# A transformer block with latent attention on eight cores: other order of the first loads, two constant-row fills by transfer, wider fillers

**Trace summary.** How to read it: one execution, slowest core, us unless ns; L and a number is a source line. 1 busy time by engine, 2 the same in 40 slices (tenths; PEclk the granted TensorE clock), 3 DMA queues, 4 the chain that set the end, 5 groups by cost and what they waited for, 6 DMA issues and landing times.

```text
span 143.7 us, 3271 instructions; the slowest of 8 cores (141.2 to 143.7 us)
## 1 busy us (share of the span) xinstructions
PE 120.6 (84%) x1210; PEld 95.1 (66%) x1210; DVE 89.8 (63%) x360; ACT 56.1 (39%) x120; POOL 47.8 (33%) x45
## 2 busy tenths in 40 slices
PE   7589896799697998989989965899996999995880
PEld 2156593777465685876876962798884889684750
DVE  6647439329797989959968759635876014665023
ACT  2101235153241665464465551235445465421111
POOL 8491643945829176364372005000001000111000
PEclk9999999779999999999999998579999999999555
DMA  3993058846796764538138308000000000000002
GB/s 101 215 318 116 2 178 222 281 137 140 218 213 188 175 193 153 115 146 193 33 146 215 143 14 219 3 5 0 2 7 0 7 0 7 0 0 0 5 0 73
DMA packets 8032, 15.03 MB, mean 105 GB/s; under 512 B 784, under 2 KB 1488, under 8 KB 8016
## 3 DMA queue, kind: packets, MB, share of 16 engines
q1 hardware_dynamic: 7440, 13.27, 32.5%
q10 hardware_dynamic: 576, 1.55, 4.3%
HBM read 10.30 MB, written 4.46 MB: 103 GB/s over the span
## 4 chain that ended last, share of the span: by engine, by line
PE 58%; DVE 25%; issue 5%; ACT 5%; DMA 5%; SPq 0%; DVEq 0%
PE psM L755 17%; PE psB L755 12%; PE psY L755 9%; PE psA L755 7%; DVE psA L503 7%; DMA W<-w 5%; PE psG L755 3%; PE psG L903 3%; DVE nmp L512 2%; DVE Qn L494 2%; PE psB L903 2%; DVE xn L612 2%; ACT Qn L360 2%; DVE bm L503 1%; PE psM L765 1%
## 5 line engine op out<-in xcount | busy, mean ns | idle before, releaser
L503 DVE CUSTOM_DVE_ANT_0 psA<-psA,causal_a 128x256 f32<-128x256 f32 x64 | 35.5, 569 | 12.8 <-PE psA L755 12.5
L378 ACT ACTIVATE P<-psB 128x512 f32<-128x512 f32 x40 | 23.8, 597 | 23.1 <-PE psB L755 22.9
L755 PE MATMUL psA<-Kst,Qst 96*128 96x256 f32 x64 | 25.4, 427 | 6.8 <-DVE bm L503 6.6
L755 PE MATMUL psB<-Qst,Kst 98*128 98x256 f32 (+3 forms) x128 | 24.2, 303 | 0.0
L755 PEld LDWEIGHTS psB<-Qst,Kst 98*128 98x128 f32 x128 | 18.5, 197 | 2.4 <-issue 1.2
L755 PEld LDWEIGHTS psA<-Kst,Qst 96*128 96x128 f32 x64 | 12.4, 197 | 10.4 <-DVE bm L503 9.7
L300 POOL TENSOR_TENSOR rstd<-varp,expo 128x1 f32<-128x1 f32 (+1 forms) x5 | 2.7, 544 | 49.6 <-DVE varp L555 49.6
L270 POOL TENSOR_TENSOR rstd<-varp,expo 128x4 f32<-128x4 f32 x8 | 8.1, 1012 | 27.3 <-DVE varp L484 27.3
L292 POOL TENSOR_TENSOR Qst<-Qn,W 96x1024 fp32r<-96x1024 f32 x8 | 15.1, 1890 | 4.4 <-PE psB L755 2.3
L755 PE MATMUL psY<-share 96*128 96x256 bf16 (+1 forms) x38 | 11.7, 383 | 1.0 <-POOL share L265 1.0
L755 PE MATMUL psY<-P,Va 128*32 128x32 f32 (+3 forms) x512 | 12.4, 248 | 0.0
(11 more groups left out here) (125 smaller groups left out, 200.8 us busy)
## 6 DMA issues: line engine op xcount, KB each, us to landing
Kst<-scratch SPq DMA_DIRECT2D x24, 256.0 KB, 4.2
scratch<-Kn SPq DMA_DIRECT2D x8, 512.0 KB, 3.6
X<-xk SPq DMA_DIRECT2D x8, 256.0 KB, 4.5
W<-w ACTq DMA_DIRECT2D x1, 768.0 KB, 10.4
W<-w ACTq DMA_DIRECT2D x1, 384.0 KB, 6.1
XO<-xo SPq DMA_DIRECT2D x1, 256.0 KB, 4.7
out<-XO SPq DMA_DIRECT2D x2, 128.0 KB, 1.8
W<-w ACTq DMA_DIRECT2D x1, 199.0 KB, 4.7
```

Source lines behind the costliest of these rows:

```text
L378: act.activation(P[b % 2][:, i], psB[:, (B_ITEMS * b + i) % 2], ACT.Exp, scale=SCALE)\
L503: dve.tensor_tensor_reduce(o, o, causal_a[:, 512 - n:512], 1.0, LOWEST, ALU.add, ALU.max, bm[:, b % 2, i:i + 1]).then_inc(S["a_reduced"], 1)
L755: return pe.matmul(o, l, r, start=start, stop=stop)
```

**Starting point.**

| what | value |
|---|---|
| time, median of 3 runs | 147.05 us (146.68 to 149.44) |
| the profiled execution's own time | 145.92 us |
| its span, slowest core | 143.7 us (cores 141.2 to 143.7) |
| TensorE busy | 120.6 us (84%) |
| VectorE busy | 89.8 us (63%) |
| ScalarE, GpSimd busy | 56.1 us, 47.8 us |
| chain that ended last | PE 58%, DVE 25%, issue 5%, ACT 5%, DMA 5% |
| HBM read, written | 10.30 MB, 4.46 MB |

**Task.**

```python
mod = (silu(c) @ wmod).reshape(8, 6, 1, 128)             # shifts, scales and gates by batch
sa, ca, ga, sb, cb, gb = mod[:, 0], ..., mod[:, 5]        # |ga|, |gb| raised to at least 0.25
h = layernorm(x) * (1 + ca) + sa                          # x: 8 batches x 512 tokens x 128
# latent attention, 16 heads of 8, latent width 64, causal
k_eff = (W_dq.T @ W_uq.T @ W_uk);  v_eff = W_uv.T @ W_o.T
c_kv = h @ W_dkv.T
attn = softmax(causal(q_lat @ c_kv.T / sqrt(8)))
x = x + ga * (attn @ c_kv) @ v_eff
h = layernorm(x) * (1 + cb) + sb
# feed-forward: a gated scan over the 8 batches as steps
for xt in h:
    ft, it = sigmoid(xt@wf.T + c@uf.T + bf), sigmoid(xt@wi.T + c@ui.T + bi)
    gt = tanh(xt@wc.T + c@uc.T + bc)
    c = ft * c + it * gt
x = x + gb * tanh(h @ wo.T + c @ uo.T + bo)
```

**Patch.** Five things change. SyncE issues the small weights ahead of batch 0, then the tokens of four batches (three before), then the masks and the feed-forward weights, which ScalarE's queue issued before; ScalarE's queue keeps the first two pieces of `W`. The rows of ones of `Kst` 2 and 3 are no longer set by GpSimd after its first power: two transfers copy them from `Kst` 0 in slot -1. `share`, which the fillers read, has 128 rows instead of 96, and the fillers use all of them (the uses with a meaning keep 96). The fillers ahead of the set-up are 9 instead of 10. One of 512 columns is put at each of three places in the set-up, and two ahead of the first turn.

```diff
-        share = sb("share", [BIAS_PARTS * 32, 128], bf16)
+        share = sb("share", [128, 128], bf16)
...
         @block.sync
         def _(sp):
-            sp.dma_start(X[:, 0], xk[0]).then_inc(x_in[0], 16)
             sp.dma_start(W64[:, :], w64).then_inc(S["w64_in"], 16)
-            for b in range(1, 3):
+            for b in range(4):
                 sp.dma_start(X[:, b], xk[b]).then_inc(x_in[b], 16)
+            for name, (first, last) in zip(("w_causal", "w_rest"), LOADS[2:]):
+                c0, c1 = AT[first][0], AT[last][1]
+                sp.dma_start(W[:, c0:c1], w128[:, c0:c1]).then_inc(S[name], 16)
...
-                if has(s + 7) and s + 7 >= 3:
+                if has(s + 7) and s + 7 >= 4:
                     sp.dma_start(X[:, s + 7], xk[s + 7]).then_inc(x_in[s + 7], 16)
-                if s == -3:
+                if s == -2:
                     sp.dma_start(XO[:, :, :], xo).then_inc(S["xo_in"], 16)
+                if s == -1:
+                    sp.wait_ge(S["ones_rows"], 1)
+                    for i in range(2, KBUF):
+                        sp.dma_start(Kst[i][STACK:STACK + MAX_ROWS].bitcast(f32),
+                                     Kst[0][STACK:STACK + MAX_ROWS].bitcast(f32)).then_inc(S["ones_in"], 16)
...
             ones_rows(0, 2)
             power(0)
-            pool.wait_ge(S["rstd1"], 1)
-            ones_rows(2, 4)
...
-            for name, (first, last) in zip(("w_a", "w_mod", "w_causal", "w_rest"), LOADS):
+            for name, (first, last) in zip(("w_a", "w_mod"), LOADS):
...
                 if i == 0:
-                    pe.wait_ge(S["ones_rows"], min(b + 1, KBUF))
+                    pe.wait_ge(S["ones_rows"], min(b + 1, 2))
+                    if b > 1:
+                        pe.wait_ge(S["ones_in"], 16 * (KBUF - 2))
...
                 mm(bank[:, 0:columns], share[:, :],
-                   share[:, 0:64].unsqueeze(1).to_broadcast([BIAS_PARTS * 32, columns // 64, 64]))
+                   share[:, 0:64].unsqueeze(1).to_broadcast([128, columns // 64, 64]))
...
             pe.wait_ge(S["ones_ready"], 2)
-            for _ in range(10):
+            for _ in range(9):
                 keep_clock_early(512)
...
             mm(psB[0:KVL, 1, C:2 * C], w("W_uv"), w("W_oT")).then_inc(S["set_mm"], 1)
+            keep_clock_early(512)
             pe.wait_ge(S["set_v"], SET_A)
             mm(psB[0:KVL, 0, 0:C], w("W_uk"), A_T[:, :]).then_inc(S["set_mm"], 1)
+            keep_clock_early(512)
             pe.wait_ge(S["set_values"], 1)
...
             modulations(0, 2)
+            keep_clock_early(512)
             pe.wait_ge(S["set_v"], SET_KE)
...
                 if has(s + 4):
+                    if s == -4:
+                        for _ in range(2):
+                            keep_clock_early(512)
                     turn(s + 4)
```

More of the change, by code:

```diff
@@ L144, in build @@
         names = """w64_in w_a w_mod w_causal w_rest xo_in set_v set_values set_mm th_done silu_done mod_made mod_done
-            gcol_done gate_made gate_done consts ones_rows ones_ready state_set bias_done
+            gcol_done gate_made gate_done consts ones_rows ones_in ones_ready state_set bias_done
             stat1 var1 rstd1 centred1 xn0 xn1 turned1 h_done k_made k_high k_low q_made q_high q_low q_stacked
@@ L883, in gate_biases @@
                 gates = gate_bank(g)[:, 0:3 * n * TQ].rearrange("p (i g q) -> p i g q", i=n, g=3)
-                shares = share[:, 0:n * TQ].rearrange("p (i q) -> p i q", i=n)
+                shares = share[0:BIAS_PARTS * 32, 0:n * TQ].rearrange("p (i q) -> p i q", i=n)
                 for j in range(3):
@@ L916, in output_inputs @@
                 if n % 2 == 0:
-                    mm(z_bank(n), share[:, :], bias_parts[:, 3 * C:].unsqueeze(1).to_broadcast([96, 2, C]), True, False)
+                    mm(z_bank(n), share[0:BIAS_PARTS * 32], bias_parts[:, 3 * C:].unsqueeze(1).to_broadcast([96, 2, C]), True, False)
                 mm(z_part(n), h2T[:, n].rearrange("p i q -> p (i q)"), w("woT"), False, False)
```

**Outcome.** The edit cost 1.4% of the run time.

The change made the kernel slower: 148.25 us median of four runs (147.89 to 148.88) against 146.87 us of the kernel before beside it, a ratio of 1.0138 (95% interval 1.0104 to 1.0172). The profiled execution took 148.32 us, with a span of 146.1 us on its slowest core, core 3.

What follows compares the result with a forecast made beforehand. The prediction took the first thirty microseconds as a chain with nothing beside it, whose gains start later slots earlier. Gains of 1.0 + 1.5 + 2.5 less 0.5 made 4.5 us, hence 142.6 us, range 140.2 to 145.4 us.

Steps and rivals of the forecast that it cites:

- The added fillers cost 0.5 us, partly in idle time and at the higher clock.: Set-up on TensorE: five added fillers less the one removed cost about 1 us at the higher speed, counted as 0.5 us.
- Fillers raise TensorE's clock by about 8 us: TensorE's start: fillers closing set-up gaps raise its speed by about 8 us; batch 0 saves some 3.5 us, counted 2.5 us.
- With the small weights first, 1.0 us of 2.3 us reaches the chain, as batch 0 lands only 0.5 us later.: First loads: small weights arrive at about 4.9 us, not 7.18 us; batch 0's statistics set the pace, so about 1 us gained.
- VectorE's normalising shrinks by 1.5 us, all of it saved.: Batch 0's normalising: without GpSimd's fill of constant rows beside it, four VectorE operations take 1.0 us instead of 2.49 us.
- The way to no gain that the prediction named: Start of kernel: low clock, fillers costing 1.7 us, batch 0 1.5 us later; 148 us; any result within 2% had chance 0.24.

**Why the prediction was wrong.**

The main cause of the slowdown is the five added fillers, the matmuls of constants meant to keep TensorE's clock high. They lie on the chain that leads to batch 0's keys: in the changed kernel 1.95 us of filler matmuls stand in it on the slowest core, the keys start 2.1 us later in the median of the cores (16.75 us against 14.6 us), and the time rises by a ratio of 1.0138, which is 2.0 us of 146.87 us (the medians lie 1.4 us apart). With only the five taken out the changed kernel took 146.12 us, 0.9974 of the kernel before, and the keys started at 14.7 us. The fillers' part put alone into the kernel before cost about 1% (148.42 us against 146.86 us, ratio 1.0098).

The prediction was a gain of 4.5 us, so it missed by some 6.5 us. For the fillers it counted a net gain of 2.0 us (2.5 us from an earlier clock less 0.5 us of their own time); taking them out of the changed kernel gave 2.4 us, by the ratios 1.0138 and 0.9974, so they account for 4.4 us of the miss. For the other parts it counted 2.5 us (1.0 us and 1.5 us); all of them together, without the added fillers, gave 0.4 us (ratio 0.9974, interval 0.9939 to 1.0009), which is the remaining 2.1 us.

Point by point:

- *The added fillers cost 0.5 us, partly in idle time and at the higher clock.* This is the step that turned a gain into a loss. One of the five fell into a wait; the other four ran back to back with real matmuls, at the lower of the two clocks, and cost 1.95 us. The prediction counted idle time that TensorE does not have once the first product is copied: from there until batch 0 is turned it has work without a break, as the changed kernel without the added fillers shows, whose chain runs from 9.88 to 14.02 us on TensorE alone (1.41 + 0.95 + 0.72 + 1.06 us).
- *Fillers raise TensorE's clock by about 8 us, worth 2.5 us.* Wrong in time and in size. On the slowest core the clock rose before 6 us, then batch 0 came late, TensorE had nothing to do for 3.56 us, and the granted clock was 0.83 from 7 to 10 us and 0.50 (1.2 GHz) from 10 to 19 us. The Trainium skill, in TensorE: Matmul & The Clock Gate, section "Part 1: The HAM clock gate", says that the slow clock is the default, released by activity and back after idle time; the trace agrees. On three of the eight cores the fillers did bring the higher clock ahead of batch 0's keys, whose first two matmuls took 1.65, 1.12 and 1.12 us instead of 2.07 us; none of the eight had that in the kernel before, three had it with the fillers' part alone (1.58, 1.12 and 1.46 us), and without the added fillers the shortest was 2.00 us. On the three cores of the changed kernel the step from batch 0's keys to batch 1's took 6.38, 5.86 and 5.86 us, against 6.80 us in the median of the changed kernel's cores, so even the early clock gave back only about 0.9 us. In the median this step is 7.23 us in the kernel before, 6.83 us in the changed kernel without the five fillers, and 6.81 us with the fillers' part alone: either part of the change is enough for those 0.4 us, and they do not add up. The gain was also sized on one core: the prediction's rows are of core 1, where batch 1's keys still ran at the lower clock (2.07 us), but on four of the eight cores of the kernel before they took 1.12 to 1.13 us already.
- *With the small weights first, 1.0 us of 2.3 us reaches the chain, as batch 0 lands only 0.5 us later.* The weights' first matmul did start 2.65 us earlier (4.97 us against 7.62 us, medians). But batch 0, whose 256 KB now stand behind them in the same queue, landed 3.1 us later, not 0.5 us (its statistics start at 8.1 us against 5.0 us). VectorE's program takes the statistics before it copies the first product, so that copy came 0.8 us later (9.65 us against 8.87 us). It is a trade, not a gain: with the tokens first again the changed kernel took 148.06 us, ratio 1.0111 beside 1.0138, intervals that overlap.
- *VectorE's normalising shrinks by 1.5 us, all of it saved.* The mechanism held: 2.5 us became 1.1 us in the median of the cores. The saving did not reach the end, because TensorE's own products became the limit at once: with the two fills by transfer alone the stretch from the first weight matmul to batch 0's keys shrank from 7.0 to 6.6 us, 0.4 us, and the time stayed (ratio 1.0019).
- The way to no gain that the prediction named (clock low as before, fillers for 1.7 us, batch 0 1.5 us late, the normalising's gain used up; 148 us) came near: 148.25 us, and 1.95 us of fillers. That the number fits is partly luck. Batch 0 landed 3.1 us late and not 1.5 us, which cost next to nothing beside the earlier weights, and the clock rose and fell again.

The wider `share`, the filler fewer at the start, and the other order of the later loads (tokens of the fourth batch, `XO`, masks, feed-forward weights) were not run alone. Together with the weights first and the two fills by transfer they come to the 0.9974 above, so none of them is needed for the loss; what each does by itself stays open.

**What to carry to other kernels.**

A filler is free only where the engine waits; before adding one, check in the timeline that an idle stretch really ends behind it, and price it at the clock in force there. When two transfers are both needed by the first step, putting one ahead of the other moves the wait instead of removing it, and the engine program's own order (statistics before the copy) decides which of them matters. Shortening one of two parallel branches gives only the slack of the other: here 1.4 us on VectorE were worth 0.4 us. And size a gain on every core, not on one: the clock had risen by batch 1's keys on four cores of the kernel before, and not on the core that was read.

**What the runs showed that was not expected.**

VectorE can wait for GpSimd without any semaphore between them. In the kernel before, an operation on 16 elements per partition takes 1.55 us when it starts beside GpSimd's multiplication; its neighbour of the same size, behind it, takes 0.17 us. Timeline of core 3 of the kernel before:

```profile
20.77 1.89 POOL L292 TENSOR_TENSOR Qst<-Qn,W 96x1024 fp32r<-96x1024 f32 x1 [2.11 <-DVE Qn L494]
...
21.14 1.55 DVE L620 TENSOR_SCALAR gsign<-gcol 128x16 f32<-128x16 f32 x1
...
22.81 0.17 DVE L625 TENSOR_SCALAR gabs<-gabs 128x16 f32<-128x16 f32 x1
```

It ends at 22.69 us, GpSimd's at 22.66 us. On core 1 the same operation starts 1.06 us into GpSimd's instead of 0.37 us, takes only 0.87 us, and again ends with it (22.26 us against 22.22 us). On the changed kernel's slowest core this wait stands in the chain that ended last, with 1.62 us; what removing it would give was not run. The same shows in the first normalising: 1.11 us with GpSimd quiet, 2.49 us beside part of its fill, 3.87 us beside the whole of it (3.69 us, in the kernel with only the two issues exchanged). The Trainium skill, in SBUF — State Buffer, section "SBUF: two separate sides", calls the port pair that the two engines share an exclusive lock, which GpSimd or a VectorE operation of certain forms holds for a whole instruction while the other is blocked. These rows agree with it.

The recorded clock is not always a reading. In the kernel before, the granted clock of core 3 is shown as 1.00 from the start to 25 us, while its key matmuls of batch 0 took 2.08 us and those of batch 1, of the same form, 1.12 us:

```profile
14.60 2.08 PE L755 MATMUL psM<-hT,WK 128*128 128x512 f32 x2 [0.44 <-ACT hT L338]
...
22.11 1.12 PE L755 MATMUL psM<-hT,WK 128*128 128x512 f32 x2 [0.65 <-ACT hT L338]
```

In the changed kernel, where the granted clock of core 3 is shown as 0.50 from 16 to 19 us, batch 0's take 2.07 us. Durations of one form are the safer witness of TensorE's clock at the start of a trace.
